# A transformer block with conditioned norms: the opening in another order, and other work between runs of three score pairs

### What does this kernel compute?

```python
t_attn = t_emb @ wt_attn + bt_attn
shift_a, scale_a = jnp.split(t_attn, 2, axis=-1)
xn = layernorm(x, ln1_w, ln1_b) * (1 + scale_a[:, None, :]) + shift_a[:, None, :]
q, k, v = (heads(xn @ w + b) for w, b in ((wq, bq), (wk, bk), (wv, bv)))
attn = softmax(q @ k.T / sqrt(16), axis=-1)
x = x + (merge(attn @ v) @ wo + bo)
shift_f, scale_f = jnp.split(t_emb @ wt_ffn + bt_ffn, 2, axis=-1)
xn = layernorm(x, ln2_w, ln2_b) * (1 + scale_f[:, None, :]) + shift_f[:, None, :]
return x + (gelu(xn @ w1 + b1, approximate=False) @ w2 + b2)
```

### Which lines change?

The opening is put in another order: x and the attention weights are loaded first; the low parts of the weights are made on GpSimd, all four query and key projections of batch 0 precede the loop, and the first unit's stacks are loaded straight from parts made by ScalarE and VectorE. The first layer's biases of queries and keys are made as rows and turned. The bias of the hidden layer is made in the last steps of the attention loop and no longer in its first unit. In a unit the value sums stand behind tiles 2, 5, 10 and 15 (before: 2, 6, 10, 14), and the other blocks behind 0, 5, 8, 10 and 13 (before: 0, 4, 8, 12), one batch's third query/key projection a step earlier; the other engines' parts of this work move with them. The diff cut to its core (removed functions can be read in the kernel above):

```diff
+        def values_at(i):
+
+            return ((0, 0), (0, 8)) if isinstance(i, int) and i == 0 else ((0, 13), (1, 8))
+
+        QK_NEXT = ((2, 8), (2, 13), (3, 13))
+
...
+            def load_first(stack, part, n):
+                for e in range(2):
+                    row, head = HALF * e + HD * n, PAIRS * HD * e
+                    sp.dma_start(stack[row:row + HD, 0, :, :].bitcast(F32),
+                                 part[head:head + PAIRS * HD, 0, :].bitcast(F32)).then_inc(stack_in[0], 16)
+
             sp.wait_ge(consts_ok, 1)
-            load_stacks(0, 0, 0, 0)
+            sp.wait_ge(qk_ok, 1)
+            load_first(q_stack, q_hi, 0)
+            load_first(q_stack, q_hi, 1)
+            sp.wait_ge(first_lo_ok, 1)
+            load_first(q_stack, q_lo, 2)
+            sp.wait_ge(first_lo_ok, 2)
+            load_first(k_stack, k_lo, 1)
+            sp.dma_start(w1_raw, w1.rearrange("(c p) f -> p c f", p=P)).then_inc(mlp_in, 16)
+            sp.dma_start(w2_raw, w2.rearrange("(f p) d -> p f d", p=P)).then_inc(mlp_in, 16)
...
+            weight_lo(0)
+            weight_lo(1)
+            plain_weight_lo(2)
+            plain_weight_lo(3)
+
...
+            def take_first_qk(n, bank):
+                act.wait_ge(qk_mm, n + 1)
+                act.wait_ge(qk_bias_ok, 1)
+                act.activation((q_hi, k_hi)[n][:, 0, :], bank[:, :], ACT.Identity,
+                               bias=qk_bias_now[:, C * n:C * n + 1]).then_inc(qk_ok, 1)
...
+            act.wait_ge(bias_rows_mm, 1)
+            act.copy(bias_rows, scores[1][0:B, :]).then_inc(bias_rows_ok, 1)
+            take_first_qk(0, work)
+            take_first_qk(1, shifted[1])
+            act.wait_ge(qk_ok, 2)
+            for n in (0, 2):
+                for e in range(2):
+                    row, head = HALF * e + HD * n, PAIRS * HD * e
+                    act.dma_start(k_stack[row:row + HD, 0, :, :].bitcast(F32),
+                                  k_hi[head:head + PAIRS * HD, 0, :].bitcast(F32)).then_inc(stack_in[0], 16)
+            take_qk(0, 2)
+            take_qk(0, 3, shifted[1])
...
+            def take_first_qk(n, bank):
+
+                dve.wait_ge(qk_ok, n + 1)
+                k = C * n
+                dve.scalar_tensor_tensor((q_lo, k_lo)[n][:, 0, :], bank[:, :], qk_bias_now[:, k:k + 1],
+                                         (q_hi, k_hi)[n][:, 0, :].bitcast(F32), ALU.add,
+                                         ALU.subtract).then_inc(first_lo_ok, 1)
...
-                        if g in (0, 2) and t in (1, 5) and live(i - 1, B):
-                            take_pv(UB * (i - 1) + g + t // 4, g + t // 4, i - 1)
...
-                            if g == 0 and t % 2 == 1:
-                                hidden_bias(t // 2)
-                            if (g, t) == (1, TILES - 1):
-                                pe.wait_ge(bias_ok, 3)
-                            if (g, t) == (1, 0):
-                                pe.wait_ge(w_lo_ok, 4)
-                        if t % G == 0:
-                            project(i, g, t)
-                        if g in (0, 2) and t in (0, 4) and live(i - 1, B):
-                            u = UB * (i - 1) + g + t // G
-                            if t == 4:
-                                wait(pe, attn_ok, u)
-                            elif g == 0:
-                                wait(pe, x1_ok, 2 * i - 2)
-                                wait(pe, qk_ok, 4 * i + 2 if live(i, B) else 0)
-                            elif live(i + 1, B):
-                                wait(pe, xm_lo_ok, 2 * i + 4)
-                            elif live(i, B):
-                                wait(pe, v_next_ok, 2 * B)
-                            else:
-                                wait(pe, ym_lo_ok, 2)
-                            turn_pv(u)
-                        if not live(i, B) and (g, t) in ((0, 12), (1, 4)):
-                            wait(pe, attn_ok, UB * B - 2)
-                            wait(pe, ym_lo_ok, int(t == 4))
-                            turn_y(0, int(t == 4), work)
+                            if (g, t) == (0, 0):
+                                pe.wait_ge(w_lo_ok, 2)
+                                pe.wait_ge(bias_ok, 2)
+                                pe.wait_ge(mod_step, 8)
                         if t == 2 and live(s - 1, UNITS):
                             turn_max(s - 1, (g + 1) % 2, g)
                         if t == 2 and live(s - 3, UNITS):
                             sum_values(s - 3, (g + 1) % UB, T - 1, i if g == 3 else i - 1)
-                        if t in (6, 10, 14) and live(s - LAG, UNITS):
-                            sum_values(s - LAG, (g + LAG) % UB, (t - 6) // G, i if g >= LAG else i - 1)
-
-            def hidden_bias(m):
-
-                pe.wait_ge(mlp_in, 32)
-                pe.wait_ge(mod_step, 12)
-                for c in range(C):
-                    last = pe.matmul(pv[:, B * m:B * m + B], w1_raw[:, c, P * m:P * m + P], offs[:, 1, c, :],
-                                     start=(c == 0), stop=(c == C - 1))
-                if m == FT - 1:
-                    last.then_inc(bias_mm, 1)
+                        if t in (5, 10, 15) and live(s - LAG, UNITS):
+                            sum_values(s - LAG, (g + LAG) % UB, t // 5 - 1, i if g >= LAG else i - 1)
+                        project(i, g, t)
+                        turn(i, g, t)
+                        if not live(i, B) and g == 0 and t in (6, 8):
+                            hidden_rows((t - 6) // 2)
+                        if not live(i, B) and (g, t) == (0, TILES - 1):
+                            turn_hidden()
+                        if not live(i, B) and (g, t) in ((0, 13), (1, 8)):
+                            wait(pe, attn_ok, UB * B - 2 + g)
+                            wait(pe, ym_lo_ok, g)
+                            turn_y(0, g, work)
+
+            def hidden_rows(n):
+
+                if n == 0:
+                    pe.wait_ge(max_ok, TILES * UNITS)
+                    pe.wait_ge(m_lo_ok, UNITS)
+                    pe.wait_ge(ffn_step, 7)
+                    pe.wait_ge(mlp_lo_ok, 2)
+                product((scores[0], scores[2])[n][0:B, :], [parts((offs_hi, offs_lo), ALL, 1, c, ALL) for c in range(C)],
+                        [parts((w1_hi, w1_lo), ALL, c, slice(S * n, S * n + S)) for c in range(C)]).then_inc(hidden_mm, 1)
+
+            def turn_hidden():
+
+                pe.wait_ge(hidden_rows_ok, 2)
+                for n in range(FT):
+                    last = pe.transpose(scores[0][:, B * n:B * n + B], hidden_sb[:, P * n:P * n + P], ident[0:B, 0:B])
+                last.then_inc(bias_mm, 1)
 
             def project(i, g, t):
 
-
                 if live(i, B):
-                    if (g, t) == (0, 8):
-                        wait(pe, qk_ok, 4 * i + 2)
+                    first = isinstance(i, int) and i == 0
+                    if (g, t) == (0, 8) and not first:
+                        wait(pe, qk_ok, 4 * i + 3)
                         wait(pe, attn_ok, UB * i - 2)
-                        project_qk(i, 2)
-                    if (g, t) == (0, 12):
-                        wait(pe, qk_ok, 4 * i + 3)
                         project_qk(i, 3)
-                    if (g, t) == (1, 0):
+                    if (g, t) == values_at(i)[0]:
                         wait(pe, qk_ok, 4 * i + 4)
-                        project_v(i, 0)
-                    if (g, t) == (1, 4):
+                        project_v(i, 0, (0,) if first else (0, 1))
+                    if (g, t) == (0, 4) and first:
+                        project_v(i, 0, (1,))
+                    if (g, t) == values_at(i)[1]:
                         wait(pe, v_next_ok, 2 * i + 1)
-                        project_v(i, 1)
+                        wait(pe, attn_ok, UB * i - 1)
+                        project_v(i, 1, (0,) if first else (0, 1))
+                    if (g, t) == (0, 12) and first:
+                        project_v(i, 1, (1,))
                 if live(i + 1, B):
-                    if (g, t) == (1, 8):
-                        wait(pe, v_next_ok, 2 * i + 2)
-                        turn_x(i + 1, 0)
-                    if (g, t) == (1, 12):
-                        wait(pe, xm_lo_ok, 2 * i + 3)
-                        turn_x(i + 1, 1)
-                    if (g, t) == (2, 8):
+                    if (g, t) == QK_NEXT[0]:
                         wait(pe, xm_lo_ok, 2 * i + 4)
                         wait(pe, attn_ok, UB * i)
                         project_qk(i + 1, 0)
-                    if (g, t) == (2, 12):
+                    if (g, t) == QK_NEXT[1]:
                         wait(pe, qk_ok, 4 * i + 5)
+                        wait(pe, at_lo_ok, 2 * i - 1)
                         project_qk(i + 1, 1)
+                    if (g, t) == QK_NEXT[2]:
+                        wait(pe, attn_ok, UB * i + 1)
+                        project_qk(i + 1, 2)
```

(171 more changed lines are left out.)

194 lines of the change are left out of this document (103 added, 91 removed).

### What did one profiled run look like?

How to read it: one execution, slowest core, us unless ns; L and a number is a source line. 1 busy time by engine, 2 the same in 40 slices (tenths; PEclk the granted TensorE clock), 3 DMA queues, 4 the chain that set the end, 5 groups by cost and what they waited for, 6 DMA issues and landing times.

```text
span 728.2 us, 13984 instructions
## 1 busy us (share of the span) xinstructions
PE 699.7 (96%) x4304; PEld 429.2 (59%) x4304; DVE 486.2 (67%) x937; ACT 445.5 (61%) x830; POOL 273.3 (38%) x234
## 2 busy tenths in 40 slices
PE   7999999999999999999999999999999999999997
PEld 7865434445444444444444544534378999999996
DVE  4167697887888888879788788788233545445410
ACT  3202677767777776867776777777954454445542
POOL 3563207306215223420630620310054566646653
PEclk8675799999999999999999999999999999999999
DMA  8322331222112211222122212220000000000001
GB/s 308 100 59 70 128 78 47 52 66 58 46 48 59 69 45 44 62 66 49 44 59 65 53 44 56 63 60 2 3 1 1 30 30 7 22 29 29 29 1 58
DMA packets 25143, 38.93 MB, mean 53 GB/s; under 512 B 6646, under 2 KB 10012, under 8 KB 25116
## 3 DMA queue, kind: packets, MB, share of 16 engines
q1 hardware_dynamic: 22876, 32.82, 17.4%
q10 hardware_dynamic: 2240, 5.77, 2.0%
HBM read 8.67 MB, written 4.19 MB: 18 GB/s over the span
## 4 chain that ended last, share of the span: by engine, by line
PE 77%; DVE 12%; issue 5%; ACT 1%; SPq 1%; POOL 1%; DMA 1%; DVEq 1%; ACTq 0%
PE work L848 14%; PE scores L848 12%; PE pv L916 12%; PE shifted L952 12%; PE scores L934 8%; DVE neg_max L754 7%; PE shifted L1129 6%; PE pv L1129 3%; PE scores L1129 3%; PE work L905 1%; PE work L867 1%; ACT probs L497 1%; SPq L310 1%; DVE at_lo L636 1%; PE pv L1004 1%
## 5 line engine op out<-in xcount | busy, mean ns | idle before, releaser
L754 DVE TENSOR_REDUCE neg_max<-scores 128x1 f32<-128x512 f32 x512 | 330.5, 683 | 89.3 <-PE scores L934 88.6
L497 ACT ACTIVATE probs<-shifted 128x512 f32<-128x512 f32 x504 | 276.7, 601 | 78.3 <-PE shifted L952 75.9
L934 PE MATMUL scores<-k_stack,q_stack 48*128 48x512 f32 x512 | 199.7, 473 | 12.8 <-DVE neg_max L754 9.5
L952 PE MATMUL shifted<-q_stack,k_stack 50*128 50x512 f32 x504 | 195.7, 459 | 0.1
L952 PEld LDWEIGHTS shifted<-q_stack,k_stack 50*128 50x128 f32 x504 | 81.2, 186 | 126.4 <-ACT probs L497 106.0
L916 PE MATMUL pv<-probs,v_ones 128*32 128x512 f32 x1024 | 137.3, 608 | 0.8 <-ACT probs L497 0.7
L433 POOL TENSOR_TENSOR q_stack<-probs,q_stack 128x512 fp32r<-128x512 f32 x64 | 82.8, 1299 | 99.7 <-ACT probs L573 94.7
L934 PEld LDWEIGHTS scores<-k_stack,q_stack 48*128 48x128 f32 x512 | 81.1, 191 | 33.3 <-DVE neg_max L754 25.6
L570 ACT ACTIVATE q_stack<-scores,b_now 128x512 fp32r<-128x512 f32 x64 | 44.1, 690 | 87.0 <-PE scores L848 87.0
L342 POOL TENSOR_TENSOR rstd<-mean_var,eps 128x4 f32<-128x4 f32 x16 | 3.2, 201 | 169.1 <-DVE mean_var L600 169.1
L356 POOL TENSOR_TENSOR q_hi<-q_lo,zero 128x512 fp32r<-128x512 f32 x16 | 16.6, 1039 | 95.9 <-ACT q_lo L460 95.9
(11 more groups left out here) (171 smaller groups left out, 1182.3 us busy)
## 6 DMA issues: line engine op xcount, KB each, us to landing
q_stack<-q_hi SPq DMA_DIRECT2D x128, 64.0 KB, 2.3
k_stack<-k_hi SPq DMA_DIRECT2D x128, 64.0 KB, 2.2
q_stack<-q_lo SPq DMA_DIRECT2D x64, 64.0 KB, 2.3
k_stack<-k_lo SPq DMA_DIRECT2D x64, 64.0 KB, 2.3
out_dram<-resid ACTq DMA_DIRECT2D x8, 512.0 KB, 2.7
probs<-in_L_cond_w_dram SPq DMA_DIRECT2D x2, 1024.0 KB, 9.5
resid<-in_x_dram SPq DMA_DIRECT2D x1, 2048.0 KB, 7.8
resid<-in_x_dram SPq DMA_DIRECT2D x1, 1536.0 KB, 14.8
```

The costliest lines, as they stand in the source:

```text
L497: act.activation(probs[:, kt % 2, h, :], bank[:, :], ACT.Exp, scale=float(HD) ** -0.5).then_inc(exp_ok, 1)
L754: dve.tensor_reduce(neg_max[:, g % 2, col:col + 1], score_bank(g, t)[:, :], AX.X, ALU.max, negate=True).then_inc(max_ok, 1)
L934: pe.matmul(score_bank(g, t)[:, :], q_stack[rows, g, pair, P * qt:P * qt + P], k_stack[rows, g, pair, :], start=True, stop=True).then_inc( ...
L952: pe.matmul(shifted_bank(i, slot, t)[:, :], k_stack[rows, slot, pair, P * kt:P * kt + P], q_stack[rows, slot, pair, :], start=True, stop=T ...
```

### How fast was the old version?

| what | us |
|---|---|
| time, median of 3 runs (732.6 to 735.52) | 735.02 |
| profiled execution, its time | 730.31 |
| its span | 728.2 |
| TensorE (PE) busy | 699.7 |
| VectorE (DVE) busy | 486.2 |
| ScalarE (ACT) busy | 445.5 |
| GpSimd (POOL) busy | 273.3 |

### Did it help?

Change in run time: +7.4%.

The changed kernel takes 788.1 us (median of 4 runs, 786.76 to 789.28) where the kernel before, beside it, takes 733.81 us: a ratio of 1.0739, 95% interval 1.0702 to 1.0776. It is 54 us slower; 22 us less was forecast. The profiled execution took 786.76 us, its span is 785.0 us (728.2 before).

A forecast was written before the change was run, and what follows sets the result against it. The loop over batches was taken as bound by TensorE, busy 57.33 of 58.85 us a batch. Loop -12, opening -13 and end +3 summed to -22 us, so 713 us, range 701 to 726 us.

The forecast's parts named there:

- The loop's term: Loop over batches: shorter by 1.5 to 2 us a batch, about 12 us in all.
- The saved passes: TensorE in the loop: 89 passes a batch against 96, at 0.22 us each, saving 1.5 us a batch.
- The opening and the end: Before the first shifted product: 13 us less; hidden bias at the end, twelve products of 512 columns: about 3 us more.
- the opening's two terms: Start: first score about 7 us earlier by reordered transfers and splits; stretch to first shifted product about 6 us shorter.
- The way to the other side: Loop: VectorE holds three score banks, its other operations stall TensorE, 3 us more a batch, 752 us; at most one in twelve.

### Why was the prediction wrong?

- **The main cause.** The change moved TensorE's blocks so that between one block in the single bank `work` (the one tile of TensorE's result memory that the loop's projections and most of its transposes share) and the next one in it there is often only a run of three score pairs, 0.9 us. Before, a run, a block of sums and a second run lay there. In the changed kernel VectorE empties the bank only behind the maximum of a score tile that TensorE computes in that very run: a wait for the tile, 0.69 us for the maximum, then 0.25 and 0.42 us on the bank. The kernel before had the same order but time for it. TensorE idles 1.0 to 1.1 us at seven such places of a batch; at three of them the way passes through ScalarE too. With TensorE's order of the change and only VectorE's steps on the bank one place earlier the kernel took 756.84 us instead of 788.1 and a batch 63.30 us instead of 67.75; the wait for the attention output fell from 4.1 us a batch to nothing.
- **A second cause of the same kind.** The turned maxima of a unit lie in a score bank until VectorE has split them into a high and a low part. Before, a block of other work stood between the fourth and the sixth score tile of the next unit; now none does, and the sixth tile, which reuses that bank, waits for the split: the run takes 1.92 us for 0.90. With the split alone one maximum earlier a batch took 65.28 us for 67.75. Both edits of VectorE's order together: 735.95 us, 60.81 us a batch. With TensorE's transposes put ahead of the value sums as well it was 724.63 us and 59.06 us a batch, so 8.7 of the 8.9 us that a batch had lost came back by order alone.
- **The step that failed** is "VectorE's sixteen maxima a unit come closer together, but its other work is spread more evenly over the units, so I expect 1.5 to 2 us a batch". It compared how long each engine is busy and took TensorE's waits as they were. They grew from 1.2 to 9.8 us a batch, while TensorE was busy for 57.49 us (57.33 before) and VectorE for 49.70 (49.47 before). The loop's term in the forecast's sum, -12 us, came out at about +66: from the first to the last exponential the changed kernel takes 525.0 us for 456.2, of which 3 are the hidden bias.
- **The saved passes** were sized well: a run of three score pairs was to take four passes of 0.22 us, and its six products take 0.90 us where nothing holds them. With both edits of VectorE's order and the transposes ahead of the sums, a batch is 59.06 us with 2.7 us of waits, against 58.85 with 1.2 before: without the waits 56.4 against 57.7, 1.3 us less for the 1.5 forecast. TensorE's busy time says the same, 55.95 us against 57.33. That is worked out from two traces and not measured by itself.
- **The opening and the end** came out as a sum, with two errors in it that offset each other in part. With the new opening and the old places the kernel took 721.69 us, 10.4 us less than the 732.11 of the kernel before beside it (8.2 less by the spans of the two profiled executions); -13 + 3 = -10 was forecast. The first exponential came 11.3 us earlier, and the loop with the hidden bias in its last steps took 3.2 us more for 3 forecast. Of the opening's two terms, the first score tile came 9.3 us earlier (27.34 us for 36.65) where 7 were forecast, but the stretch from there to the first shifted product shrank only by 2.0 us (31.4 for 33.4) where 6 were. TensorE's busy time in that stretch did fall by 6.5 us, from 32.0 to 25.5; 4.5 us of it came back as idle time. The longest wait there, 2.7 us, is for a copy of projected values on ScalarE, which stands behind two casts of the hidden layer's weights, 1.9 us each, that start only when those weights have been loaded, at 34.95 us.
- **The way to the other side** named VectorE as the limit: it holds the three score banks, each of its other operations becomes a wait of TensorE, 3 us a batch and 752 us. The loss was three times that. Part of it fits: the split of the maxima is such an operation on a score bank, and moving it gave 2.47 us a batch. The larger part goes through `work`, which the rival did not name, and VectorE's load was not the limit: it was busy for 49.70 of 67.75 us, a smaller share than before, and moving its steps without removing any gave 6.94 us a batch back.

The Trainium skill, "TensorE: Matmul & The Clock Gate", section "Architectural detail: the array is 16× 32×32, not 1× 128×128", says that VectorE takes its instructions strictly in order. The trace agrees: in the changed kernel with only TensorE's transposes moved ahead of the value sums (785.91 us, nothing gained), the reciprocal of a bank whose transposes had begun at 298.82 us started at 301.54 us, behind a maximum that VectorE began only at 300.94 us, when its score tile was there.

The Trainium skill, "Perfetto Trace Analysis", section "Matmuls", advises that independent groups of products should rotate through different PSUM banks, so that emptying one overlaps the next. The trace shows what one bank for all this work costs in the new order, 7.5 us a batch of waits; in the old order the list of waits has none for it. A second bank alone would not remove 1.1 us of the 7.5: the output projection, which waited that long for the low part of the turned attention output, reads it as an operand. A second bank was not tried, since the loop's tiles take up all the banks that the kernel has declared (three of scores, three shifted, one of sums, one for other work).

What stays open: whether the last 2.0 us of waits a batch on VectorE's steps, which pass through ScalarE first, can be hidden, and so whether runs of three pairs can be worth anything on top of the new opening. As far as measured they are not: 724.63 us with them, 0.9907 of the kernel before beside it, and 721.69 us without, 0.9862; the two 95% intervals overlap.

### What carries over to other kernels?

When blocks of work move on one engine, write down for each shared buffer the whole round trip, from the block that fills it through the queue of the engine that empties it to the next block that needs it, and set it against the work that stands between the two blocks in the new order. Busy times by engine don't show this: here all of them stayed within 1 us and a batch got 15% longer. Where such a step stands behind another instruction in its engine's queue, look at what that instruction waits for; making the data ready sooner gains nothing while that is what holds the queue (67.73 us a batch for 67.75 here).
